# Layer 2's chunked recurrence with tokens on the rows, in two interleaved groups, and its gated output by units of four sequences

## Chip, cores and metric

One Trainium2 chip, of which the kernel uses one core. The metric is the device time of one execution in microseconds (us), the median of several runs. Engines: TensorE (PE; its weight loads are shown apart as PEld), VectorE (DVE), ScalarE (ACT), GpSimd (POOL), SyncE (SP, which here only issues transfers).

## What is computed

Four transformer layers on x of [8, 512, 128], all float32; each is an attention and a feed-forward part. Only layer 2's attention is changed. It is a gated delta rule: for each of 8 sequences and 4 heads a 32x32 state is carried from token to token.

```python
q, k, v = l2norm(silu(conv(q_in))), l2norm(silu(conv(k_in))), silu(conv(v_in))
alpha, beta = sigmoid(.)*0.98 + 0.01, sigmoid(.)
def step(state, inp):                      # one token, every sequence and head
    old   = einsum('bhvk,bhk->bhv', state, kt)
    state = a4*(state - b4*outer(old, kt)) + b4*outer(vt, kt)
    read  = rmsnorm(einsum('bhvk,bhk->bhv', state, qt)).reshape(B, D)
    out   = ot * (read @ W_out + b_out) * ramp
```

The kernel does this by chunks of 32 tokens (CHUNK), 16 per sequence (CHUNKS). Within a chunk the tokens' mutual influence is a triangular 32x32 system per sequence and head. With T its inverse, X = V - A, A = (state read with the chunk's keys), U = T X: the chunk's output is (state read with the queries) + (masked q.k products) U, and the new state is (decayed state) + (keys)^T U.

## The kernel before

`layer2_attention` runs four stages, each its own block with a barrier of all engines behind it; `store` (ChunkStore) carries tensors between them.

`chunk_products` (L2637) works one sequence after the other: projections, convolution, norms, gates, decays, and per chunk the operands of the recurrence. DVE writes them to SBUF with channels on the rows (partitions): `kq` (scaled keys and queries), `ak` (masked products and decayed keys), `vb` (values), `last` (decay over a chunk). The matrices of the triangular systems go from `l_sb` to DRAM by four transfers per sequence on SP's queue (L2684), after DVE's last-but-one operation of a sequence (L2960); the block ends when they have landed.

`invert_chunks` (L2979) loads all 512 systems (one transfer, L3007), inverts them on DVE and POOL at once, and stores them to `t_dram` (L3009).

`chunk_recurrence` (L3029) first loads the inverses with tokens on the rows: 16 transfers each on SP's and ACT's queue (L3057), all awaited by ACT. Then 16 steps in a loop. Sequences form two groups (g) of four. A step has three rounds of matmuls, each for group 0 and then group 1, four matmuls per group and one per sequence: L3084 reads the state with keys and queries, L3091 multiplies by T, L3099 makes output and new state. The four heads of a sequence sit in one 128x128 matrix that is block-diagonal (`sdiag`, `tdiag`, `udiag`), loaded as the weights; the moving operand has 64 or 32 columns. Around them, per group: DVE L3170 makes X and L3174 transposes it; DVE L3184 and ACT L3137 spread U into `udiag`; DVE L3191 adds to the state, L3193 transposes it, L3196 adds the output; DVE L3201 and ACT L3146 spread the state into `sdiag`. ACT also copies the next step's operands (L3113, L3114) and spreads T (L3119).

`gated_output` (L3206) works by sequence, in a loop: ACT copies the outputs (L3275) and squares them (L3276), PE sums over each head's 32 channels (L3235), ACT takes the root (L3278), DVE the reciprocal (L3290), PE turns and expands it (L3241, L3246), DVE multiplies (L3296), PE multiplies by W_out (L3251), DVE adds bias, ramp and gate (L3300, L3302), PE transposes back (L3257), DVE adds to x (L3305). The steps of one sequence wait for each other, and Sqrt and Copy each bring a table load on ACT.

Of the kernel before, what the change touches and what calls it, by code (L numbers as in the profile page):

```python
# [2636 lines left out]
def chunk_products(core, name, A, store, table_rows):  # L2637
# [6 lines left out]
        "k_read", "kdiag_a", "kdiag_v", "prod_ready", "l_ready", "all_read")}  # L2644
    l_saved = core.sem(name + "_l_saved")
    fetched = [core.sem(f"{name}_fetched{i}") for i in range(2)]
    with ExitStack() as ctx:
# [17 lines left out]
        l_sb = sb("l_sb", [P, CHUNKS, CHUNK])  # L2665
# [7 lines left out]
        def _(sp):  # L2673
# [201 lines left out]
        def _(dve):  # L2875
# [34 lines left out]
            def operands_of(b):  # L2910
# [43 lines left out]
                dve.tensor_tensor(store.ak[:, :, b, 32:64], chunks(ktok[:, :]),  # L2954
# [6 lines left out]
                dve.tensor_tensor(store.ak[:, :, b, 0:32], prod[:, :, 32:64], chunks(dec[:, :]), ALU.mult)\  # L2961
# [17 lines left out]
def invert_chunks(core, name, l_dram, t_dram):  # L2979
# [4 lines left out]
    loaded, started, done, saved = (core.sem(f"{name}_{n}") for n in ("loaded", "started", "done", "saved"))  # L2984
    with ExitStack() as ctx:
# [43 lines left out]
def chunk_recurrence(core, name, store, t_dram, o_all):  # L3029

    nc = core.nc
    HB = BATCH // 2
    S = {n: core.sem(f"{name}_{n}") for n in (
        "loaded", "const_ready", "operands", "step_done", "s_ready", "so_ready", "x_ready", "o1_done", "u_ready", "u_diag_a", "u_diag_v",
        "c_ready", "s_turned", "s_diag_a", "s_diag_v")}
    with ExitStack() as ctx:
        sb = lambda n, s, dt=F32: core.sb(name + "_" + n, s, dt, ctx)
        t_all = sb("t_all", [P, BATCH, CHUNKS, CHUNK])  # L3040
        kq, ak = sb("kq", [P, 2, BATCH, 64]), sb("ak", [P, 2, BATCH, 64])
        tdiag = sb("tdiag", [P, 2, BATCH, P])
        state, turned = sb("state", [P, BATCH, RD]), sb("turned", [P, BATCH, RD])
        sdiag, udiag = sb("sdiag", [P, BATCH, P]), sb("udiag", [P, BATCH, P])
        xT, xtok, o1 = sb("xT", [P, BATCH, RD]), sb("xtok", [P, BATCH, RD]), sb("o1", [P, BATCH, RD])
        ps_a = core.ps(name + "_ps_a", [P, 2, 512], ctx=ctx)
        ps_u = core.ps(name + "_ps_u", [P, 2, 512], ctx=ctx)
        ps_c = core.ps(name + "_ps_c", [P, 2, 512], ctx=ctx)
        block = ctx.enter_context(nc.Block())
        of = lambda ps, g, w: ps[:, g, 0:HB * w].rearrange("p (b k) -> p b k", b=HB)  # L3050

        def load(eng, heads_of):

            with eng.Fori(0, BATCH) as b:
                for h in heads_of:
                    dst = t_all[32 * h:32 * h + 32, bass.ds(b, 1), :, :].rearrange("s o c t -> s (o c) t")
                    eng.dma_start(dst, t_dram[bass.ds(b, 1), h].rearrange("o c s t -> s (o c) t")).then_inc(S["loaded"], 16)  # L3057

        @block.sync
        def _(sp):  # L3060
            load(sp, (0, 1))

        @block.gpsimd
        def _(pool):
            pool.memset(sdiag[:, :, :], 0.0)
            pool.memset(udiag[:, :, :], 0.0)
            pool.memset(tdiag[:, :, :, :], 0.0)
            pool.memset(state[:, :, :], 0.0)
            pool.drain()
            pool.sem_inc(S["const_ready"], 1)  # L3070

        @block.tensor
        def _(pe):
            pe.wait_ge(S["const_ready"], 1)
            with pe.Fori(0, CHUNKS // 2) as r:
                for k in range(2):
                    pe.wait_ge(S["operands"], r * 2 + k + 1)
                    for g in range(2):
                        n = 2 * k + g

                        pe.wait_ge(S["s_diag_a"], r * 4 + n + 1)
                        pe.wait_ge(S["s_diag_v"], r * 4 + n + 1)
                        for b in range(HB * g, HB * g + HB):
                            last = pe.matmul(of(ps_a, g, 64)[:, b - HB * g, :], sdiag[:, b, :], kq[:, k, b, :],  # L3084
                                             start=True, stop=True)
                        last.then_inc(S["so_ready"], 1)
                    for g in range(2):
                        n = 2 * k + g
                        pe.wait_ge(S["x_ready"], r * 4 + n + 1)
                        for b in range(HB * g, HB * g + HB):  # L3090
# [983 lines left out]
```

## Time and profile before

| | us |
|---|---|
| three runs | 3016.22, 3008.20, 3011.72; median 3011.72 |
| the profiled execution, its own time | 3013.74 |
| its span | 3012.0 |
| chunk_products, from the first weights used to the barrier | about 200, to 1509.2 |
| invert_chunks | 66, 1509.2 to 1575.2 |
| chunk_recurrence | 182, 1575.2 to 1757.3 |
| gated_output | 98, 1757.3 to 1855.2 |

Over the whole span PE is busy 71%, DVE 56%, ACT 40%, POOL 37%; the granted clock of TensorE is 0.788 of full speed on average. Layer 2's attention from 1310 on is 545 us of it, and what follows (layer 2's feed-forward part, layer 3) starts only when it has ended. Stages are told from each other by the start time, a source line by L and its number. A busy time of PE counts a matmul from its start to its modelled end, so matmuls of a pipelined run overlap in it. "x16" in a row counts instructions: an f32 matmul stands as two, called passes in this text.

### The profile page before, as it was taken

What the parts mean: (1) busy time and instruction counts of PE and PEld (TensorE: products, weight loads), DVE (VectorE), ACT (ScalarE), POOL (GpSimd) and SP (SyncE); (2) the same over time, 40 slices, a digit from 0 to 9 for tenths busy, and PEclk for the clock granted to TensorE, in tenths of its full rate; (3) what the DMA queues carried; (4) which work ended last, traced back from release to release, by engine and by line L of the source; (5) the groups of instructions that cost most, each with busy time, mean ns of one, the idle gap of its engine ahead of it and who ended that gap; (6) DMA issues with size and microseconds to landing.
All of it is one profiled execution on the core that took longest, in us unless ns stands there. A gap on an engine that the chain in (4) does not pass through costs nothing. (4 is left out here: it accounts for less than half of the span.)

```text
span 3012.0 us, 41331 instructions
## 1 busy us (share of the span) xinstructions
PE 2132.0 (71%) x13954; PEld 1302.5 (43%) x13973; DVE 1692.0 (56%) x4286; ACT 1190.8 (40%) x1934; POOL 1106.1 (37%) x1519
## 2 busy tenths in 40 slices
PE   3856362639984999758808975259458889679999
PEld 3430031424442677635508953157324444234444
DVE  5999756246636333358764433643256677455555
ACT  2759230117662133335404544003115556434444
POOL 4758410032211356464060001033353430157676
PEclk9985575759996999967655555559759999789999
DMA  3542110212211055511021000013242321043330
GB/s 82 136 114 84 39 46 3 62 29 35 40 16 34 17 178 181 147 34 32 11 72 16 0 2 0 2 61 99 60 62 50 50 37 22 1 102 62 60 63 11
DMA packets 141663, 161.83 MB, mean 54 GB/s; under 512 B 51018, under 2 KB 111212, under 8 KB 139164
## 3 DMA queue, kind: packets, MB, share of 16 engines
q1 hardware_dynamic: 116636, 113.60, 16.8%
q0 software_dynamic: 14656, 43.15, 5.3%
q10 hardware_dynamic: 10176, 2.62, 0.6%
q8 instruction: 106, 1.74, 0.2%
q14 instruction: 89, 0.73, 0.1%
HBM read 105.70 MB, written 32.97 MB: 46 GB/s over the span
## 5 line engine op out<-in xcount | busy, mean ns | idle before, releaser
L1452 ACT ACTIVATE l3a_pT<-l3a_ps_s 128x1024 f32<-128x1024 f32 x160 | 163.2, 1025 | 119.9 <-PE l3a_ps_s L1338 119.6
L983 ACT ACTIVATE l1a_pT<-l1a_ps_s 128x1024 f32<-128x1024 f32 x160 | 161.6, 1024 | 69.0 <-PE l1a_ps_s L898 67.8
L1324 PE MATMUL l3a_ps_m<-l3a_kT,l3a_qT 57*128 57x384 bf16 (+3 forms) x512 | 130.3, 324 | 64.6 <-DMA l3a_qT<-l3a_mT 25.6
L673 POOL TENSOR_TENSOR l3f_act<-l3f_act,l3f_wb 128x512 f32<-128x512 f32 x128 | 172.2, 1345 | 10.2
L613 ACT ACTIVATE l3f_up<-l3f_ps_u,l3f_b 128x512 f32<-128x512 f32 x128 | 88.0, 687 | 212.9 <-PE l3f_ps_u L564 212.9
L631 DVE TENSOR_SCALAR l3f_gate<-l3f_ps_g,l3f_b 128x512 f32<-128x512 f32 x128 | 96.1, 750 | 126.3 <-PE l3f_ps_g L561 125.9
L561 PE MATMUL l3f_ps_g<-xT,l3f_w 128*128 128x512 f32 x256 | 131.8, 596 | 11.5 <-DMA l3f_wb<-l3f_rows_dram 11.5
L574 PE MATMUL l3f_ps_y<-l3f_act,l3f_w 128*128 128x512 f32 x256 | 131.4, 596 | 0.8 <-POOL l3f_act L673 0.7
L564 PE MATMUL l3f_ps_u<-xT,l3f_w 128*128 128x512 f32 x256 | 131.4, 595 | 0.0
L3846 DVE SCALAR_TENSOR_TENSOR l1f_act<-l1f_ps_u,l1f_w,l1f_gate 128x256 f32<-128x256 f32 x132 | 63.9, 484 | 119.6 <-ACT l1f_gate L3824 119.6
L663 POOL TENSOR_SCALAR l3f_up<-l3f_up 128x512 f32<-128x512 f32 x128 | 78.8, 615 | 131.1 <-ACT l3f_up L613 129.4
L1539 DVE TENSOR_REDUCE l3a_negm<-l3a_ps_m 128x1 f32<-128x512 f32 x128 | 82.4, 685 | 74.0 <-PE l3a_ps_m L1338 73.3
L1351 PE MATMUL l3a_ps_s<-l3a_qT,l3a_kT 60*128 60x128 bf16 (+3 forms) x512 | 120.9, 311 | 0.3 <-ACT l3a_pT L1452 0.3
L3084 PE MATMUL l2r_ps_a<-l2r_kq,l2r_sdiag 128*128 128x64 f32 x256 | 58.3, 423 | 86.2 <-ACTq L3121 86.2
L639 DVE SCALAR_TENSOR_TENSOR l3f_act<-l3f_up,l3f_sig 128x512 f32<-128x512 f32 x128 | 108.5, 848 | 19.1 <-POOL l3f_up L663 17.9
L156 POOL TENSOR_TENSOR l2f_ln_rstd<-l2f_ln_rstd,neghalf 128x4 f32<-128x4 f32 x8 | 8.1, 1008 | 283.0 <-DVE l2f_ln_shift L123 283.0
L3688 POOL DMA_INDIRECT l1f_xs<-l1f_xn_dram,l1f_tok x88 | 87.8, 998 | 44.8 <-issue 27.2
L1338 PE MATMUL l3a_ps_m<-l3a_masks 64*128 64x128 bf16 (+2 forms) x640 | 100.1, 242 | 0.0
L3787 PE MATMUL l1f_ps_g<-l1f_xsT,l1f_w 128*128 128x256 f32 x264 | 84.7, 403 | 19.6 <-DVE l1f_act L3846 15.4
L3824 ACT ACTIVATE l1f_gate<-l1f_ps_g,l1f_w 128x256 f32<-128x256 f32 x132 | 62.6, 474 | 90.6 <-PE l1f_ps_u L3788 89.6
L1396 PE MATMUL l3a_ps_o<-l3a_pT,l3a_vaug 128*32 128x512 f32 (+3 forms) x1024 | 97.3, 454 | 0.7 <-issue 0.5
L1542 DVE TENSOR_REDUCE l3a_bmax<-l3a_ps_m 128x4 f32<-128x512 f32 x128 | 82.3, 685 | 27.3 <-PE l3a_ps_m L1338 26.2
(762 smaller groups left out, 6023.3 us busy)
## 6 DMA issues: line engine op xcount, KB each, us to landing
l3f_wb<-l3f_rows_dram SPq DMA_DIRECT2D x7, 2048.0 KB, 15.2
l0s_x_dram<-l0s_part SPq DMA_DIRECT2D x16, 384.0 KB, 2.6
l2f_w<-L_w SPq DMA_DIRECT2D x8, 768.0 KB, 4.8
l3a_kT<-l3a_part SPq DMA_DIRECT2D x96, 64.0 KB
table_y<-l1f_y SPq DMA_DIRECT2D x44, 128.0 KB, 1.8
l1a_qT<-l1a_q_turned SPq DMA_DIRECT2D x84, 64.0 KB
l3a_qT<-l3a_part SPq DMA_DIRECT2D x84, 64.0 KB
l0f_spread<-l0f_rows_dram SPq DMA_DIRECT2D x8, 512.0 KB
```

What stands on the lines that cost most here:

```text
L561: pe.matmul(ps_g[:, s % 2, :], w1[:, e, c, :], xb, start=True, stop=True).then_inc(S["g_ready"], 1)
L564: pe.matmul(ps_u[:, s % 2, :], w1[:, e, C + c, :], xb, start=True, stop=True).then_inc(S["u_ready"], 1)
L574: last = pe.matmul(ps_y[:, b % 2, :], w2[:, e, c, :], act_out[:, s % RING, :], start=False, stop=end)
L631: dve.tensor_scalar(gate[:, s % RING, :], ps_g[:, s % 2, :], b1[:, e, c:c + 1], 7.0, ALU.add, ALU.min)\
L639: dve.scalar_tensor_tensor(out=act_out[:, s % RING, :], in0=up[:, s % RING, :], scalar=1.0 / SLOPE, in1=sig[:, s % RING, :], op0=ALU.mult, ...
L673: pool.tensor_tensor(act_out[:, s % RING, :], act_out[:, s % RING, :], wb[:, b % 2, e, :], ALU.mult)\
L983: act.activation(pT[:, g % 2, u, :, :], ps_s[:, n % 2, :, :], ACT.Exp, scale=SCALE)\
L1324: pe.matmul(ps_m[:, par, at:at + w], qT6[rows(par, k), i, p, t * P:(t + 1) * P], kT6[rows(par, k), i, p, 0:w], start=(at, p) == items[0][0 ...
L1338: last = pe.matmul(blocks[:, :, cut], masks[rows(par, 64), half, :], src, start=False, stop=True, skip_group_check=True)
L1351: pe.matmul(ps_s[:, n % 2, par, at:at + w], kT6[rows(par, 60), i, p, j * P:(j + 1) * P], qT6[rows(par, 60), i, p, j * P:BLK], start=(p, j) ...
L1396: last = pe.matmul(ps_o[32 * i:32 * i + 32, j * P:BLK], vaug[:, b % 2, j, h, :], pT[:, g % 2, u, i % 2, at:at + BLK - j * P], start=(j == ...
L1452: act.activation(pT[:, g % 2, u, :, :], ps_s[:, n % 2, :, :], ACT.Exp, scale=SCALE)\
```

## The change

In `chunk_products` the keys, products and values are written to a buffer `akv` with tokens on the rows (the values after one more DVE transpose), saved to DRAM in 12 transfers per sequence on SP's queue, after the four of `l_sb`. `invert_chunks` loads them back, 8 transfers behind its own load, in the arrangement: rows = 4 sequences x 32 tokens. `chunk_recurrence` is written out without a loop; its matmuls use parts of TensorE's array: weights of 128 rows x 32 columns (reads of the state; four such side by side), 32x32 (T and the products; four on the diagonal), 32 rows x 128 columns (new state). X and U need no transpose and no spreading. The inverses come in four parts (128 transfers, all on SP). POOL scales the state, ACT copies the output and squares it, DVE sums the squares. `gated_output` takes all norms at once and then works by 8 units (a group of four sequences x 128 tokens), pipelined, with two buffers of everything.

```diff
 chunk_products, sync:
-                sp.wait_ge(l_saved, b * 64 + 64)
+                sp.wait_ge(S["all_read"], b + 1)
+                for n in range(3):
+                    for h in range(RHEADS):
+                        at = n * P + 32 * h
+                        sp.dma_start(store.akv_dram[b, :, :, at:at + 32].rearrange("c s k -> s c k"),
+                                     akv[32 * h:32 * h + 32, b % 2, n, :, :]).then_inc(akv_saved[b % 2], 16)
...
 chunk_products, vector:
-                dve.tensor_tensor(store.vb[:, :, b, :], chunks(qkv_s[:, u, V, :]), chunks(beta[:, :]), ALU.mult)\
+                dve.tensor_tensor(vb[:, :], qkv_s[:, u, V, :], beta[:, :], ALU.mult)\
                    .then_inc(S["k_read"], 1)
                 dve.transpose(ktok[:, :], kq_n[:, 0, :])
-                dve.drain()
+                if b >= 2:
+                    dve.wait_ge(akv_saved[u], 16 * 12 * (b // 2))
+                dve.drain()
+                dve.transpose(akv[:, u, VB, :, :].rearrange("p c k -> p (c k)"), vb[:, :])
...
 invert_chunks, sync:
+            for b in range(BATCH):
+                rows = slice(32 * (b % 4), 32 * (b % 4) + 32)
+                sp.dma_start(store.akv[rows, b // 4, :, :], store.akv_dram[b].rearrange("c s k -> s c k"))\
+                  .then_inc(operands_loaded, 16)
...
 chunk_recurrence:
+        def load(eng, seqs):
+            for i in range(CHUNKS // PART):
+                for b in seqs:
+                    for h in range(RHEADS):
+                        eng.dma_start(t_all[row4(b % 4), b // 4, PART * i:PART * i + PART, h, :],
+                                      t_dram[b, h, PART * i:PART * i + PART].rearrange("c s t -> s c t")).then_inc(t_loaded[i], 16)
...
+            for c in range(1, CHUNKS - 1):          # POOL
+                for g in range(2):
+                    pool.wait_ge(S["state_ready"], 2 * (c - 1) + g + 1)
...
+                    for h in range(RHEADS):
+                        rows = row4(h)
+                        last = pool.tensor_tensor(scaled[rows, mine, :], sdiag[rows, mine, 32 * h:32 * h + 32],
...
+            def read_state(c, g):
+                if c:
+                    pe.wait_ge(S["state_ready"], 2 * (c - 1) + g + 1)
+                for i in range(4):
+                    last = pe.matmul(ps[row4(i), BANK_A + g, COL_A:COL_A + P], store.kq[:, c, HB * g + i, 0:32],
+                                     sdiag[:, HB * g + i, :], start=True, stop=True)
...
+                for i in range(4):
+                    pe.matmul(ps[row4(i), BANK_O + g, 0:P], store.kq[:, c, HB * g + i, 32:64], sdiag[:, HB * g + i, :],
...
+            def solve(c, g):
+                if c % PART == 0 and g == 0:
+                    pe.wait_ge(t_loaded[c // PART], 16 * BATCH * RHEADS)
+                pe.wait_ge(S["x_ready"], 2 * c + g + 1)
+                for h in range(RHEADS):
+                    for i in range(4):
+                        last = pe.matmul(ps[row4(i), BANK_A + g, COL_U + 32 * h:COL_U + 32 * h + 32],
+                                         t_all[row4(i), g, c, h, :], x[row4(i), g, 32 * h:32 * h + 32],
...
+            def write_state(c, g):
+                pe.wait_ge(S["u_ready"], 2 * c + g + 1)
+                if c < CHUNKS - 1:
+                    n = 2 * c + g
+                    if n:
+                        pe.wait_ge(S["state_ready"], n)
+                    for i in range(4):
+                        last = pe.matmul(ps[:, BANK_C + i, 0:P], of(KD, c)[row4(i), g, :], u[row4(i), g, :],
...
+                for h in range(RHEADS):
+                    for i in range(4):
+                        cols = slice(32 * h, 32 * h + 32)
+                        last = pe.matmul(ps[row4(i), BANK_O + g, cols], of(AQ, c)[row4(i), g, cols], u[row4(i), g, cols],
...
+            for c in range(CHUNKS):
+                for stage in (read_state, solve, write_state):
                     for g in range(2):
+                        stage(c, g)
...
 vector, for every c: x of both groups, sum_squares(c - 1) of both, u of both, then per group
+                        for h in range(RHEADS):
+                            rows, cols = row4(h), slice(32 * h, 32 * h + 32)
+                            last = dve.tensor_tensor(sdiag[rows, mine, cols], scaled[rows, mine, :],
+                                                     ps[rows, BANK_C:BANK_C + 4, cols], ALU.add)
+                        last.then_inc(S["state_ready"], 1)
...
 gated_output, tensor:
+            for n in range(UNITS + 2):
+                if n < UNITS:
+                    turn_o(n)            # 4 transposes, after POOL's multiply by the norms
+                if 1 <= n <= UNITS:
+                    multiply(n - 1)      # w_out, 128x512
+                if n >= 2:
+                    turn_y(n - 2)        # 4 transposes
```

## Rows read from the trace of the kernel before

**Rows 1.** Stages by windows: window, length, busy (count) of PE, PEld, DVE, ACT, POOL, PEclk, DMA share, GB/s

```profile
1310.00:1509.10 199.10, 161.70 (x680) 111.64 (x680) 143.86 (x319) 94.44 (x131) 65.73 (x83) 0.75 0.13 25
1509.10:1575.20 66.10, 0.00 (x0) 0.00 (x0) 45.83 (x62) 0.00 (x0) 46.10 (x65) 0.50 0.16 64
1575.20:1590.80 15.60, 0.00 (x0) 0.02 (x1) 0.00 (x0) 2.69 (x6) 3.59 (x4) 0.50 0.87 135
1590.80:1757.30 166.50, 165.18 (x768) 164.99 (x768) 81.10 (x320) 87.62 (x250) 0.00 (x0) 0.50 0.00 0
1757.30:1855.20 97.90, 59.55 (x184) 38.88 (x184) 26.78 (x50) 32.16 (x42) 0.00 (x0) 0.50 0.01 1
```

**Rows 2.** Timeline of a recurrence step: start, duration, engine, line, instruction, count

```profile
1662.98 3.49 PEld L3084 LDWEIGHTS l2r_ps_a<-l2r_kq,l2r_sdiag 128*128 128x128 f32 x16
...
1669.76 3.53 PEld L3099 LDWEIGHTS l2r_ps_c<-l2r_ak,l2r_udiag 128*128 128x128 f32 x16
...
1673.30 3.49 PEld L3084 LDWEIGHTS l2r_ps_a<-l2r_kq,l2r_sdiag 128*128 128x128 f32 x16
```

**Rows 3.** Timeline of chunk_products: a run of full passes at full clock

```profile
1471.26 3.59 PE L2752 MATMUL l2p_ps<-xT,l2p_w_taps 128*128 128x512 f32 x8
```

**Rows 4.** Timeline of the gated output, from one sequence's multiply to the next's

```profile
1803.54 0.69 DVE L3296 TENSOR_TENSOR l2g_on<-l2g_o_s,l2g_ps 128x512 f32<-128x512 f32 x1 [1.19 <-PE l2g_ps L3246]
...
1804.28 2.07 PE L3251 MATMUL l2g_ps<-l2g_on,l2g_w_out 128*128 128x512 f32 x2 [0.78 <-DVE l2g_on L3296]
1804.33 1.28 ACT L3275 ACT_TABLE_LOAD   x1 [6.62 <-DVE l2g_on L3296]
...
1809.98 0.79 DVE L3300 TENSOR_SCALAR l2g_y<-l2g_ps,l2g_b_out,l2g_ramp 128x512 f32<-128x512 f32 x1
...
1811.68 1.11 PE L3257 MATMUL l2g_ps<-ident,l2g_y 128*128 128x128 f32 x4 [1.95 <-DVE l2g_y L3302]
...
1814.83 0.69 DVE L3296 TENSOR_TENSOR l2g_on<-l2g_o_s,l2g_ps 128x512 f32<-128x512 f32 x1 [1.19 <-PE l2g_ps L3246]
```

**Rows 5.** Layer 0 on part-arrays: PE timeline; then two windows, columns as rows 1

```profile
65.33 2.95 PE L2069 MATMUL l0a_ps<-ident,l0a_qT 64*32 64x64 f32 x144 [0.52 <-ACT l0a_qT L2193]
...
117.77 0.39 PE L2087 MATMUL l0a_ps<-l0a_land,xT 102*128 102x128 bf16 x4
118.08 0.96 PE L2101 MATMUL l0a_ps<-l0s_phi,l0s_vaug 128*32 128x128 f32 x16
...
65.00:78.00 13.00, 10.50 (x512) 10.01 (x512) 1.00 0.18 41
...
118.00:119.00 1.00, 1.00 (x20) 0.53 (x17) 1.00 (x4) 0.81 (x1) 0.72 (x3) 0.64 0.96 221
```

**Rows 6.** Recurrence by lines: busy us, mean ns | idle before, releaser

```profile
L3184 DVE COPY l2r_udiag<-l2r_ps_u 32x128 f32<-32x128 f32 x64 | 18.0, 281 | 29.7 <-PE l2r_ps_u L3091 29.2
...
L3170 DVE TENSOR_TENSOR l2r_xT<-l2a_vb,l2r_ps_a 128x128 f32<-128x128 f32 x32 | 9.2, 288 | 46.5 <-PE l2r_ps_a L3084 46.5
L3129 ACT ACTIVATE l2r_o<-l2r_ps_a 128x128 f32<-128x128 f32 x32 | 8.9, 278 | 45.0 <-DVE l2r_xtok L3174 45.0
```

**Rows 7.** By lines, a DVE transpose and a POOL multiply; last, POOL in the inversion's timeline

```profile
L2949 DVE STREAM_TRANSPOSE l2p_ktok<-l2p_kq_n 128x512 f32<-128x512 f32 x8 | 5.6, 706 | 0.0
...
L673 POOL TENSOR_TENSOR l3f_act<-l3f_act,l3f_wb 128x512 f32<-128x512 f32 x128 | 172.2, 1345 | 10.2
...
1521.28 0.58 POOL L2997 TENSOR_TENSOR l2i_outer_p<-l2i_l,l2i_t 128x135 f32<-128x135 f32 x1
```

**Rows 8.** Transfers: L2684's issues (ns); sizes and landing of two; L3729's landings

```profile
L2684 SPq DMA_DIRECT2D l2a_l_dram<-l2p_l_sb x32: 303/492/542, 1342.8 to 1506.8; - x32
...
l2a_l_dram<-l2p_l_sb SPq DMA_DIRECT2D x32, 64.0 KB, 2.0
l2i_l<-l2a_l_dram SPq DMA_DIRECT2D x1, 2048.0 KB, 8.0
...
DMA to landing us min/median/max: 4.4/4.8/6.0
```

More of the change, by code:

```diff
@@ L2644, in chunk_products @@
         "k_read", "kdiag_a", "kdiag_v", "prod_ready", "l_ready", "all_read")}
+    AQ, KD, VB = range(3)
+    akv_saved = [core.sem(f"{name}_akv_saved{i}") for i in range(2)]
     l_saved = core.sem(name + "_l_saved")
@@ L3046, in chunk_recurrence @@
[L3046 to L3057 removed]
+        t_all = sb("t_all", [P, 2, CHUNKS, RHEADS, CHUNK])
@@ L3230, in _ @@
         @block.tensor
         def _(pe):
-            def squares(b):
-                pe.wait_ge(S["squared"], b + 1)
-                for t in range(TPB):
-                    last = pe.matmul(ps[:, 0, t * RHEADS:(t + 1) * RHEADS], sq[:, t * P:(t + 1) * P], ones4[:, :],
-                                     start=True, stop=True)
-                last.then_inc(S["ss_ready"], 1)
-            def turn_norms(b):
-                pe.wait_ge(S["recip_ready"], b + 1)
-                pe.transpose(ps[0:16, 0, P:2 * P], r[:, :], core.ident[:, :]).then_inc(S["r_turned"], 1)
@@ L3262, in _, with turn_o @@
-            pe.wait_ge(S["loaded"], 80)
-            squares(0)
-            turn_norms(0)
-            expand_norms(0)
-            with pe.Fori(0, BATCH - 1) as b:
-                sequence(b, True)
-            sequence(BATCH - 1, False)
+            def turn_o(n):
+                pe.wait_ge(S["normed"], n + 1)
+                if n >= 2:
+                    pe.wait_ge(S["o_copied"], n - 1)
+                for c in range(PART):
+                    last = pe.transpose(ps_o[:, n % 2, c * P:(c + 1) * P], on[:, n % 2, c * P:(c + 1) * P], core.ident[:, :])
+                last.then_inc(S["o_turned"], 1)
@@ new lines, in multiply, with turn_y @@
+            def multiply(n):
+                pe.wait_ge(S["o_copied"], n + 1)
+                if n >= 2:
+                    pe.wait_ge(S["gated"], n - 1)
+                pe.matmul(ps_y[:, n % 2, :], w_out[:, :], onT[:, n % 2, :], start=True, stop=True).then_inc(S["y_ready"], 1)
+            def turn_y(n):
+                pe.wait_ge(S["gated"], n + 1)
+                if n >= 2:
+                    pe.wait_ge(S["added"], n - 1)
+                for i in range(HB):
+                    last = pe.transpose(ps_t[:, n % 2, i * P:(i + 1) * P], y[:, n % 2, i * P:(i + 1) * P], core.ident[:, :])
+                last.then_inc(S["y_turned"], 1)
@@ L3307, in _, with add @@
+            def add(n):
+                g, q = split(n)
+                dve.wait_ge(S["y_turned"], n + 1)
+                xr = x_by_tile[:, g, q, :, :]
+                dve.tensor_tensor(xr, xr, tiles(ps_t[:, n % 2, :]), ALU.add).then_inc(S["added"], 1)
             dve.memset(epsb[:, :], 1e-6)
-            dve.wait_ge(S["ramp_exp"], 1)
             dve.drain()
-            dve.sem_inc(S["o_normed"], 1)
-            norms(0)
-            with dve.Fori(0, BATCH - 1) as b:
-                sequence(b, True)
@@ L3314, in _ @@
-            sequence(BATCH - 1, False)
+            dve.sem_inc(S["eps_ready"], 1)
+            dve.wait_ge(S["root_ready"], 1)
+            flat = r[:, :, :, :].rearrange("p c g h -> p (c g h)")
+            dve.reciprocal(flat, flat).then_inc(S["recip_ready"], 1)
+            dve.wait_ge(S["ramp_ready"], 1)
+            dve.wait_ge(S["loaded"], 48)
+            for n in range(UNITS + 1):
+                if n < UNITS:
+                    gate(n)
+                if n:
+                    add(n - 1)
```

320 lines of the change are left out of this document (128 added, 192 removed).

## The prediction

> **What bounds the kernel now.** First the windows by stage: behind chunk_products come 66 us of inversion, 182 of recurrence (15.6 of loading, 166.5 of steps) and 98 of gated output [rows 1]. No other stage runs beside them, so a microsecond saved there is one saved at the end; what the change does not touch keeps its time.
>
> In the recurrence PE is the bound: 165.2 of 166.5 us, at a granted clock of 0.50 [rows 1]. The timeline tells of what. A step is 1673.30 - 1662.98 = 10.32 us, three rounds of eight matmuls, each 16 passes in about 3.5 us, that is 0.22 us a pass, and the weight loads lie end to end for just as long [rows 2]. A pass with 512 moving columns takes (3.59 - 0.17)/8 = 0.43 us at full clock [rows 3] (0.17 being the tail behind the last pass), so 0.86 at half, 0.21 per 128 columns, and 0.11 for the 64 that L3084 moves. The 0.22 is therefore the load of 128 f32 columns of weights, three quarters of them zeros of the block diagonal. PE is not limited by arithmetic but by loading zeros.
>
> In the gated output nothing is full: PE 60 of 98 us, DVE 27, ACT 32 [rows 1]. One sequence takes 1814.83 - 1803.54 = 11.29 us, as a chain: multiply 2.07, two table loads of 1.28 among the norms, gate, transposes 1.11, add [rows 4]. It is a latency.
>
> **The recurrence, step by step.** Its part-arrays are new here, but layer 0 has near relatives. Sixteen passes of 128x32 weights with 128 moving columns, four side by side, took 0.96 us while the clock was mostly halved (mean 0.64) [rows 5]: four passes deep x 0.21 + tail 0.17 = 1.02 at half clock, so the four run at once. That is `read_state`: 0.43 until the state product has streamed, 0.17 of tail, 0.43 more for the output part. For the 32x32 matmuls the nearest is L2069, 64x32 weights: 144 passes in 2.95 us, 20 ns each at clock 1.00 [rows 5]. One round of T (32 passes) is then 0.65 us, plus tail. Weights of 32 rows x 128 f32 columns are shown nowhere; bounded below by four running at once, 2 x 0.21 + 0.17 = 0.6 us, above by loads in turn as today, 8 x 0.22 + 0.17 = 1.9 [rows 2]. I take 0.6, since every part-array in the trace does overlap.
>
> DVE's operations on 128 elements a row cost 0.28 to 0.29 [rows 6]: X 0.29, U 0.28, the sum of squares 0.29 (taken as X), the state update 4 x 0.29 = 1.16. A hop from engine to engine costs about 0.05: L3296 ends at 1804.23, L3251 starts at 1804.28 [rows 4].
>
> Now one step, T0 being the end of group 0's update on DVE. `write_state` of group 1 waits for it (the banks are shared), so PE: 0.05 + 0.6, then DVE's update of group 1 until 1.85. PE meanwhile goes on with the products (0.65) and group 0's reads, is free at 2.0, and reads group 1's state by 2.6; X of group 1 is done at 2.93. T of group 0 starts when PE has issued the second reads, 2.86, and ends at 3.67; DVE, after two sums of squares, gives U at 3.99. T of group 1 is issued until 4.15, so new state 0: 4.15 to 4.75, update to 5.95. The period is 5.95 us. Between differently shaped parts PE may drain: L2101 starts 0.08 us before the end of the group ahead of it (117.77 + 0.39) [rows 5], where passes of one shape overlap by the tail of 0.17. So about 0.1 a change, of which two to three lie on this path: 6.2 us.
>
> The Trainium skill ("TensorEngine Tiling (Array Packing)", Tiling Modes, Key Properties) says that changing the mode, not just the tile, drains the engine. The start at 118.08 agrees with a small drain; by the row the sum holds 0.1 a change, and free changes would make it 5.95.
>
> Beside it: DVE's own work is 4.0 us a step (8 x 0.29 for updates, 2 each of X, U, sums). POOL scales four slices of 128 elements a group, at 0.58 each by a POOL multiply of 135 elements [rows 7], 2.3 us a group, 4.6 a step. Group 0's is wanted 4.8 after its state is ready: hidden while the period stays above 4.6. Below that POOL binds. ACT has 4 x 0.28 = 1.1 us.
>
> Start: all inverses now go over SP's queue, 32 transfers per part. At 0.49 each [rows 8] the first part is issued in 15.7 us and lands 2.0 later [rows 8]; T of chunk 0 starts 18 us into the stage. The next parts follow every 15.7 us, four steps need 25, so they are hidden (a period under 3.9 would uncover them). From that T to the last one 15 x 6.2 = 93, then U, products, ACT's copy and square, last sum: 3.7. Stage: 18 + 93 + 3.7 = 114.7 against 15.6 + 166.5 = 182.1 [rows 1]: **-67.4**.
>
> **The gated output.** A unit on PE at half clock: 4 transposes 0.9 (1.11 less the tail), the multiply 1.7 (2 x 0.86), 4 transposes 0.9 [rows 4]: 3.5 us. Everything else fits under it: POOL's multiply 1.35 [rows 7], ACT's copy at most 4 x 0.28 = 1.1 [rows 6], DVE 0.79 + 0.69 + 0.69 and a drain, 2.5 [rows 4]; every wait is on something at least one unit old. First unit: root, reciprocal, up to three table loads of 1.28 [rows 4], multiply, transpose, copy, product, gate, transpose, add, together 12.2, and 1 of block edges. 12.2 + 7 x 3.5 + 1 = 37.7 against 97.9: **-60.2**.
>
> **What is paid ahead.** DVE has one more transpose per sequence, 0.71 [rows 7], and is busy 144 of 199 us there [rows 1]; seven of eight on the path, **+5.0** (bounds 0 and 5.7). SP issues 16 transfers a sequence instead of 4, 8 us where a sequence takes (1506.8 - 1342.8)/7 = 23 [rows 8], so DVE's new wait on `akv_saved` is for transfers two sequences old. Only behind the last sequence do twelve issues lie open before the barrier: 12 x 0.49 = **+5.9** [rows 8]. In the inversion eight loads (6.3 MB) are queued behind the 2 MB load that everything waits for, 8.0 us [rows 8]. Layer 2's feed-forward issues two 768 KB loads within 0.5 us, and landings of that line go from 4.4 to 6.0 us [rows 8], which looks like one after the other: **+1** (bounds: 0, and +24 if all nine shared equally, (2.1 + 6.3)/2.1 x 8.0 - 8.0). They then have 50 us of inversion to land in.
>
> **Sum.** 3013.74 - 67.4 - 60.2 + 5.0 + 5.9 + 1 = 2898.0 us in the profiled execution, which lay 2.0 above the median of the runs: **2896 us**.
>
> **Rivals.**
> (a) The clock rises. PE would stream most of the time instead of loading; the stretches of dense passes run at 1.00 [rows 3, 5], against it speaks 0.50 in both stages now [rows 1]. Passes halve, DVE's updates stay: the same walk gives a period of 5.2 (18 + 78 + 3.5 = 99.5, -82.6) and a unit of 2.5 by DVE (29.5, -68.4): 2873 us.
> (b) The parts of different rows take turns. With loads of 32x128 in turn, both new-state rounds on the path grow by 1.3, a period of 8.7: stage 18 + 130.5 + 3.7 = 152.2, 2933 us. If instead the 32x32 matmuls that write one bank take turns, T and products cost 32 x 0.053 = 1.7 us each, PE alone has 2 x (0.86 + 1.7 + 0.43 + 1.7) = 9.4, with drains 9.9 a step: 18 + 148.5 + 5 = 171.5, 2953 us. Against it: L2069 also writes one bank from two row halves, with two column parts in each; taking turns it would need 144 x 0.053/2 = 3.8 us and took 2.95 [rows 5]. The Trainium skill says what this rival rests on (same page, Restrictions and Gotchas): different row tiles cannot access the same PSUM bank simultaneously. The row at 65.33 speaks against that.
> (c) Slower than before: no overlap of parts at all. A step has 176 passes: 48 of 128 columns and 128 of 32, one by one 48 x 0.21 + 128 x 0.053 = 17 us. Stage 18 + 255 + 13 = 286, +104: 3067 us. It decides from a period of 13.9 us (79 ns a pass), where the recurrence gives back all that the gated output brings. L2069's passes come every 20 ns [rows 5].
> (d) It doesn't do what it says: transfers govern, the operands come late in the inversion (+24) and first inverses by 0.64 an issue (+5): 2925 us.
>
> **Chances.** Forecast 0.50 (2880 to 2915), (a) 0.20, (b) 0.20, (c) 0.04, (d) 0.06. The range 2864 to 2956 leaves out (c) and tails. Within 0.3% (9 us), which is about what a measurement of this kernel can tell from no change, lies almost nothing: faster 0.94, same 0.02, slower 0.04.
>
> **What the profile after would show.** Right: steps of 6.2 us with PE idle between rounds, `read_state` 1.0 us for 16 passes, T 0.65 + 0.17, DVE's updates the longest piece (4 x 0.29), recurrence stage near 115 us, gated units every 3.5 us with PE without a pause, clock 0.50 in both, twelve more SP issues ahead of the inversion. Wrong: a cadence of 53 ns or more among 32x32 passes (b, c), 0.22 among the 32x128 (b), a window at clock 1.00 (a), the first T later than 18 us after the barrier or the inversion starting more than 9 us after it (d), or a PE that waits for POOL's scaled state.

## The result, and the profile after

| | before | after |
|---|---|---|
| median of the runs, us | 3011.59 (3008.2 to 3016.2, 4 runs) | 2880.2 (2873.9 to 2884.2, 4 runs) |
| ratio | | 0.9561, 95% interval 0.9539 to 0.9582 |
| profiled execution / its span | 3013.74 / 3012.0 | 2880.43 / 2878.7 |

The kernel is 131 us faster. The forecast was 2896, the range 2864 to 2956; the time lies at the lower edge of what the forecast called its own (2880 to 2915), towards rival (a), the risen clock (2873). It is inside by 0.2 us, and that is luck: the clock rose in both stages, and the gated output went rival (a)'s way and not the forecast's.

The windows by stage of the kernel after, with the columns of [rows 1]. The third ends with the first T of the recurrence:

```profile
1310.00:1517.70 207.70, 159.84 (x680) 108.72 (x680) 147.89 (x327) 94.35 (x131) 65.54 (x83) 0.75 0.32 54
1517.70:1584.60 66.90, 0.00 (x0) 0.00 (x0) 45.55 (x62) 0.00 (x0) 45.56 (x64) 0.50 0.64 157
1584.60:1600.98 16.38, 1.94 (x32) 1.39 (x32) 0.58 (x2) 0.00 (x0) 1.20 (x2) 0.50 0.22 33
1600.98:1692.50 91.52, 71.91 (x2768) 53.86 (x2768) 57.95 (x214) 14.14 (x64) 44.06 (x112) 0.76 0.13 21
1692.50:1720.50 28.00, 18.33 (x80) 10.58 (x80) 18.97 (x27) 7.95 (x12) 8.95 (x8) 0.86 0.02 3
```

Against [rows 1]: the recurrence went from 182.1 to 107.9 us (-74.2), the gated output from 97.9 to 28.0 (-69.9). Paid ahead of them: +8.5 to the end of chunk_products (1509.2 to 1517.7) and +0.8 in the inversion. Everything else is +1.5, which makes the 133.3 of the two spans. The granted clock is no longer 0.50 in either stage: 0.76 from the first T on, 0.86 in the gated output.

PE's timeline at half clock (start, duration, engine, line, count), from one read of group 0's state to the next:

```profile
1605.56 0.66 PE L3105 MATMUL l2r_ps<-l2r_sdiag,l2a_kq 128*32 128x128 f32 x8
...
1607.43 1.08 PE L3121 MATMUL l2r_ps<-l2r_x,l2r_t_all 32*32 32x32 f32 x64
1608.49 0.81 PE L3133 MATMUL l2r_ps<-l2r_u,l2a_akv 32*128 32x128 f32 x8
...
1610.69 0.81 PE L3133 MATMUL l2r_ps<-l2r_u,l2a_akv 32*128 32x128 f32 x8 [0.81 <-DVE l2r_sdiag L3189]
...
1612.02 0.66 PE L3105 MATMUL l2r_ps<-l2r_sdiag,l2a_kq 128*32 128x128 f32 x8
```

A step takes 6.46 us at clock 0.50, where it took 10.32 [rows 2]. Every round overlaps its parts: the 64 passes of T for both groups take 1.08, (1.08 - 0.17)/64 = 14 ns each. Two things are to be seen: PE's wait for group 0's update (0.81), and how small a round of T is beside it. A step at full clock, with VectorE's update:

```profile
1629.80 0.43 PE L3105 MATMUL l2r_ps<-l2r_sdiag,l2a_kq 128*32 128x128 f32 x8
...
1631.35 0.75 PE L3121 MATMUL l2r_ps<-l2r_x,l2r_t_all 32*32 32x32 f32 x64
...
1632.80 1.18 DVE L3189 TENSOR_TENSOR l2r_sdiag<-l2r_scaled,l2r_ps 32x128 f32<-32x128 f32 x4 [0.33 <-PE l2r_ps L3133]
...
1634.12 0.50 PE L3133 MATMUL l2r_ps<-l2r_u,l2a_akv 32*128 32x128 f32 x8 [1.00 <-DVE l2r_sdiag L3189]
...
1634.93 0.42 PE L3105 MATMUL l2r_ps<-l2r_sdiag,l2a_kq 128*32 128x128 f32 x8
```

It takes 5.13 us, since VectorE's part (1.18 for a group's update) does not shrink with the clock and PE waits 1.00 for it. PE's waits over the steps (line, waited for: us in total, times, longest):

```profile
PE l2r_ps L3133 <- DVE l2r_sdiag L3189: 12.9, 15, 1.0
PE l2r_ps L3105 <- DVE l2r_sdiag L3189: 2.3, 7, 0.3
PE l2r_ps L3121 <- issue: 1.7, 3, 0.9
PE l2r_ps L3139 <- issue: 0.8, 2, 0.5
```

The gated output at full clock, VectorE and GpSimd from the timeline; against [rows 4] a unit of four sequences' tokens comes every 2.09 us (1705.27 to 1707.36), where one sequence took 11.29:

```profile
1705.27 0.81 DVE L3289 TENSOR_SCALAR l2g_y<-l2g_ps_y,l2g_b_out,l2g_ramp 128x512 f32<-128x512 f32 x1
...
1706.15 0.69 DVE L3291 TENSOR_TENSOR l2g_y<-l2g_y,l2a_og 128x512 f32<-128x512 f32 x1
...
1707.36 0.81 DVE L3289 TENSOR_SCALAR l2g_y<-l2g_ps_y,l2g_b_out,l2g_ramp 128x512 f32<-128x512 f32 x1
...
1708.07 1.05 POOL L3229 TENSOR_TENSOR l2g_on<-xT,l2g_r 128x512 f32<-128x512 f32 x1 [0.32 <-PE l2g_ps_o L3241]
1708.24 1.43 DVE L3291 TENSOR_TENSOR l2g_y<-l2g_y,l2a_og 128x512 f32<-128x512 f32 x1
```

In these rows VectorE has no gap; it is the bound. The last row is the same multiplication at twice its time: it began 0.17 us after POOL's and ended 0.55 after it. With two such collisions among the eight units the mean unit is 2.23 us.

The issues of SP (ns: min/median/max, first and last start), which answer to [rows 8]:

```profile
L2687 SPq DMA_DIRECT2D l2a_l_dram<-l2p_l_sb x32: 302/498/513, 1343.5 to 1508.6; - x32
...
L2692 SPq DMA_DIRECT2D l2a_akv_dram<-l2p_akv x96: 303/507/1370, 1345.5 to 1515.2; - x96
```

The last save of `l_sb` is issued 1.8 us later than before (1508.6 against 1506.8), and the inversion starts 9.1 us behind it where it started 2.3 behind: +6.8 for the twelve issues.

### The profile page after: what moved, and what is told of

The parts are those of the page before. It is cut to its first block and busy times, and to the rows that moved or that the text cites. A ratio compares the mean times of both kernels' runs of the same rounds, so it can differ in the third digit from the quotient of the medians.

```text
span 2878.7 us, 44520 instructions
## 1 busy us (share of the span) xinstructions
PE 2000.5 (69%) x15882; PEld 1162.5 (40%) x15901; DVE 1666.1 (58%) x4167; ACT 1090.9 (38%) x1713; POOL 1158.1 (40%) x1637
## 3 DMA queue, kind: packets, MB, share of 16 engines
q10 hardware_dynamic: 1728, 1.57, 0.4%
q8 instruction: 127, 2.08, 0.3%
## 5 line engine op out<-in xcount | busy, mean ns | idle before, releaser
L639 DVE SCALAR_TENSOR_TENSOR l3f_act<-l3f_up,l3f_sig 128x512 f32<-128x512 f32 x128 | 108.1, 845 | 14.0 <-POOL l3f_up L663 13.1
L1542 DVE TENSOR_REDUCE l3a_bmax<-l3a_ps_m 128x4 f32<-128x512 f32 x128 | 82.2, 684 | 28.4 <-PE l3a_ps_m L1338 27.3
L920 PE MATMUL l1a_ps_o<-l1a_pT,l1a_vaug 128*32 128x512 f32 (+3 forms) x1024 | 94.8, 444 | 0.0
L1338 PE MATMUL l3a_ps_s<-l3a_masks 64*128 64x128 bf16 (+2 forms) x640 | 92.9, 232 | 0.0
```

What stands on the lines that cost most here:

```text
L639: dve.scalar_tensor_tensor(out=act_out[:, s % RING, :], in0=up[:, s % RING, :], scalar=1.0 / SLOPE, in1=sig[:, s % RING, :], op0=ALU.mult, ...
L1338: last = pe.matmul(blocks[:, :, cut], masks[rows(par, 64), half, :], src, start=False, stop=True, skip_group_check=True)
```

## The experiments

Lengths "from first to last T" are read from the starts of the T round's matmuls (L3121 and its like) and leave out the load ahead. For the kernel after it is 1601.0 to 1690.0, 89.0 us: 15 steps and the last round itself, 5.90 us a step from round to round (1600.98 to 1689.43). Where the groups stand half a step apart the same length holds 15.5 steps. The in-turn and the two-queue run below leave the steps as they are and have 89.9 and 89.8 us, so under 1 us can be chance. Each such length comes from the one profiled execution of its run.

### The order of passes among the tiles

```diff
-                for h in range(RHEADS):
-                    for i in range(4):
+                for i in range(4):
+                    for h in range(RHEADS):
```

in T and in the products: the same passes, tile by tile.

> The same passes as in the changed kernel, but in the round of T and in the products the four heads of one tile come one behind the other, where they had gone round the four tiles. Theory (the tiles overlap, which is what gives a 32x32 pass its 14.5 ns): each pass then takes its 32 columns in 4 float32 passes alone, 0.053 us at half and 0.027 us at full clock for a set of four, so that the T round of both groups goes from 1.07 us to between 1.7 (full) and 3.4 us (half) and the products likewise; stage of the recurrence 107.9 -> 138 to 158 us, total +30 to +50 us. Rival (PE is limited by how fast it can be handed instructions, and the order doesn't matter): T round 1.07 us still, total within 3 us of the changed kernel's 2880.

Measured 2920.5 us, ratio 0.9681 (0.9664 to 0.9698). A T round in the timeline, and the window from first to last T:

```profile
1653.91 2.31 PE L3121 MATMUL l2r_ps<-l2r_x,l2r_t_all 32*32 32x32 f32 x64
```

```profile
1604.00:1730.90 126.90, 125.28 (x2705) 107.82 (x2707) 57.56 (x211) 13.35 (x60) 43.92 (x112) 0.50 0.10 15
```

(2.31 - 0.17)/64 = 33 ns a pass against 14, first to last T 126.9 us against 89.0. The overlap of tiles is what makes the small passes cheap, and it needs neighbours in PE's queue that use different tiles. The step is then bound by PE (125 of 127 us busy), and the clock stayed at 0.50 throughout. So the 38 us are two things: at 0.50 in both kernels a step went from 6.45 us to 8.33, 28 us in fifteen steps, and most of the other 10 are the higher clock that the kernel after had from 1620 on.

### The gated output's units one after the other

```diff
-            for n in range(UNITS + 2):
-                if n < UNITS:
-                    turn_o(n)
-                if 1 <= n <= UNITS:
-                    multiply(n - 1)
-                if n >= 2:
-                    turn_y(n - 2)
+            for n in range(UNITS):
+                turn_o(n)
+                multiply(n)
+                turn_y(n)
```

> The gated output's TensorE does the first turn, the multiplication and the second turn of one unit before the next unit's first turn; nothing else differs. Theory (units lie over each other on four engines, and that is most of the stage's gain): a unit is then its whole chain, turn 0.43 to 0.9, copy 0.7, multiplication 0.85, gating 1.5, turn 0.43 to 0.9, with hops 4.2 to 5 us against 2.1 now, less what the next unit's POOL multiplication does ahead: stage 28.0 -> 44 to 56 us, total +16 to +28 us. Rival (the gain came from the smaller amount of work per token, fewer norm products and 2 table loads in place of one per head, and the order matters little): +0 to +6 us.

Measured 2913.6 us, ratio 0.9659 (0.9640 to 0.9679). One unit on the timeline, add to add, and the stage by its window:

```profile
1715.39 0.68 DVE L3295 TENSOR_TENSOR x<-x,l2g_ps_t 128x512 f32<-128x512 f32 x1
...
1718.18 2.08 PE L3248 MATMUL l2g_ps_y<-l2g_onT,l2g_w_out 128*128 128x512 f32 x2 [0.69 <-ACT l2g_onT L3275]
...
1721.79 0.68 DVE L3295 TENSOR_TENSOR x<-x,l2g_ps_t 128x512 f32<-128x512 f32 x1
```

```profile
1699.30:1755.80 56.50, 32.57 (x80) 16.39 (x80) 17.90 (x26) 7.95 (x12) 8.33 (x8) 0.52 0.01 1
```

A unit takes 6.40 us instead of 2.1 to 2.8, and the stage 29.6 us more (last sum of squares to last add 56.1 against 26.5). The expectation's 16 to 28 was short because it priced PE at full clock: with pauses between its passes the clock stayed at 0.52, and the multiplication took 2.08 instead of 1.02. So laying the units over each other brings 30 of the stage's 70 us; the other 40 are left for fewer, larger units without norm products and with two table loads, which no run takes apart.

### The first inverses on two queues

```diff
-            load(sp, range(BATCH))
+            load(sp, (0,), range(HB))
+            load(sp, range(1, CHUNKS // PART), range(BATCH))
...
         def _(act):
+            load(act, (0,), range(HB, BATCH))
```

> The inverses of the first four chunks, 32 loads issued by SP one after the other at 0.46 to 0.57 us each, are issued half by SP and half by ScalarE's queue. Theory (the first T waits for the issuing): the first T comes 16 x 0.46 = 7.4 us earlier, at 9 us into the recurrence instead of 16.4, and the total falls by 7 us to about 2873. Rival (the transfers themselves set the time, or issuing on two queues at once slows each): first T at 13 to 16 us, total within 3 us.

Measured 2878.8 us, ratio 0.9548 (0.9531 to 0.9565): from the total it can't be told from the kernel after. The group of T by lines (busy us, mean ns | idle before, releaser):

```profile
L3122 PE MATMUL l2r_ps<-l2r_x,l2r_t_all 32*32 32x32 f32 x1024 | 15.8, 221 | 6.7 <-DMA l2r_t_all<-l2a_t_dram 5.8 <-issue 0.9
```

The wait for the inverses is 5.8 us instead of 13.1; the first read of the state starts at 1588.1 and the first T at 1595.9, 7.8 us later, where it was 15.0. From that read to the last sum the stage takes 99.5 us against 106.3, -6.8, as the theory says. (The stages ahead of it ended 2.1 us later in this profiled execution, so its span fell by 4.2 only.) Issuing set the start.

### The groups half a step apart

PE does: read of S (this group), new state (the other), T (this), products (the other), read of S for the output (this); VectorE: sum, X (this), update (the other), U (this).

```diff
-                for stage in (read_state, solve, write_state):
-                    for g in range(2):
-                        stage(c, g)
+            for m in range(2 * CHUNKS + 1):
+                read_state(*now)
+                write_state(*prev)
+                solve(*now)
+                products(*prev)
+                read_output(*now)
```

> The two groups stand half a step apart: TensorE does read of S (group now), new state (group before), T (now), products (before), read of S for the output (now); VectorE does X, the other group's state update, U. No bank, tile or operation differs. Theory (the step is one chain: update of group 0 1.17 us, new state of group 1 0.5, update of group 1 1.17, X 0.29, T of both, U, new state, as the 1.0 us waits of TensorE for VectorE's updates show): with the halves apart the chain is bound by VectorE's 4.1 us of work plus hops, so a step of 5.88 us falls to 4.4 to 5.2 us and the stage by 10 to 20 us; total about 2864. Rival 1 (changes of tile shape, twice as many per step, cost more than the overlap gives): step 6 to 6.5 us, total 2882 to 2890. Rival 2 (TensorE itself is the bound, at 73.8 us busy of 107.9): step within 0.2 us of 5.88.

Measured 2875.5 us, ratio 0.9531 (0.9515 to 0.9547), an interval that overlaps the kernel after's a little. PE's waits over the steps:

```profile
PE l2r_ps L3143 <- issue: 5.6, 6, 1.8
PE l2r_ps L3114 <- issue: 2.9, 2, 1.9
PE l2r_ps L3123 <- issue: 2.9, 5, 1.2
PE l2r_ps L3105 <- DVE l2r_sdiag L3190: 1.7, 8, 0.2
```

The waits for VectorE's update went from 15.2 us to 1.7, as meant, but first to last T only from 89.0 to 84.2, a step from 5.90 to 5.43. None of the three theories had the reason: 12 us in which PE waits for nothing that the profile shows. Those pauses are regular. Two stretches from pause to pause by windows, the first of nine blocks and the second of one, and two pauses on PE's timeline:

```profile
1615.90:1651.38 35.48, 29.42 (x1139) 20.71 (x1139) 25.16 (x90) 5.35 (x24) 19.23 (x49) 0.81 0.20 31
1623.03:1627.03 4.00, 3.48 (x126) 2.29 (x126) 3.25 (x13) 0.89 (x4) 2.75 (x8) 1.00 0.18 28
```

```profile
1631.12 0.54 PE L3143 MATMUL l2r_ps<-l2r_u,l2a_akv 32*32 32x32 f32 x23 [1.82 <-issue]
...
1678.25 0.18 PE L3143 MATMUL l2r_ps<-l2r_u,l2a_akv 32*32 32x32 f32 x1 [1.80 <-issue]
```

A block is about 127 matmuls and as many weight loads (1139 of each in the nine), and takes 3.9 us; the pauses fall at its end, though not at every one. The page of either kernel has a queue for instructions among its DMA queues (packets, MB, share of 16 engines):

```profile
q8 instruction: 127, 2.08, 0.3%
```

127 packets for PE's 15882 matmuls and 15901 loads is 250 of them and 16.4 KB a packet, and the packets follow PE's count: 131 where the small passes below add 480 matmuls and as many loads, 123 where the halved products take 512 of each away. Read in windows of 0.25 us, one such packet starts at 1612.75, 1617.0, 1620.5, 1624.5, 1628.5, 1633.0, 1637.0, 1640.5, 1645.0 and 1648.75, and where PE pauses it goes on 2.5 to 3.1 us behind the start of one (1628.5, then 1631.12). PE runs out of instructions. The transfers of the inverses are not what holds the packets up: the last is issued at 1659.0, and behind it come five more pauses, 3.4 to 4.1 us apart, one of them the 1.80 above. The Trainium skill ("Runtime: NRT & Kernel Launch", Instruction fetch mechanics) has the blocks: 16 KiB, 256 instructions, which this trace agrees with; that crossing a block's end is "mostly hidden" it does not agree with here, at 12 us of 84.

### A large pass as filler

```diff
+                    if g:
+                        pe.matmul(ps[:, BANK_A + 1, 256:512], core.ident, <128x256 of x>)
                     if n:
                         pe.wait_ge(S["state_ready"], n)
```

> The changed kernel with one more TensorE pass set per step: 128x256 float32 columns into an unused part of a bank, in the place where TensorE waits 1.0 us for VectorE's update of group 0 ahead of group 1's new state. It takes 0.43 us at full and 0.85 us at half clock and so lies within the wait. Theory (the granted clock alternates between 0.50 and 1.00 with how much TensorE does, and a step costs 6.45 us at the one and 5.13 at the other): with the filler the clock stays at 1.00 after its first rise, so the mean step falls from 5.88 to 5.2-5.4 us and the stage by 8 to 11 us, total about 2870. Rival 1 (the filler doesn't move the clock): stage within 2 us. Rival 2 (the extra work is itself late, and delays the new state at half clock): +0.2 to +0.4 us a step, total +3 to +6 us.

Measured 2878.2 us, ratio 0.9539 (0.9521 to 0.9558), which can't be told from the kernel after. First to last T by windows, and the longest of PE's waits:

```profile
1603.10:1689.20 86.10, 72.52 (x2741) 51.11 (x2745) 56.71 (x211) 13.37 (x60) 43.93 (x112) 0.91 0.14 23
```

```profile
PE l2r_ps L3135 <- issue: 2.9, 2, 1.7
```

The clock did rise, from 0.76 to 0.91, not to 1.00, and the stage fell by 2.9 us, not by 8 to 11. The rise by itself would be worth an estimated (0.91 - 0.76)/0.5 x 1.33 x 15 = 6.0 us, 1.33 being 6.46 less 5.13; the pauses for instructions grew from 2.5 to 5.8 us and took half of it back. The theory is right that the clock rises, and wrong on how far and on the time.

### More small passes in the same place

The same edit with 16 passes of 32x32 (32 matmuls) for the one large pass.

> The changed kernel with 16 more 32x32 passes (32 matmul instructions) a step, into an unused part of a bank, in the place where TensorE waits 1.0 us for VectorE's update of group 0; by the rows of the T round they take 0.45 to 0.65 us, inside the wait. Theory (TensorE's instructions come in blocks of 16 KB, 128 matmuls and their loads, and in the half-step kernel no block took less than about 4.0 us, so that 176 matmuls cost at least 5.5 us a step): 208 matmuls then cost 1.63 blocks, 6.5 us a step against 5.74 now, first T to last T 89 -> 99 to 103 us, pauses that wait for nothing of 10 us or more in all, total +9 to +13 us. Rival (the wait takes them in, as it did the one large pass set of the filler, and the pauses are chance): within 3 us of the changed kernel.

Measured 2892.2 us, ratio 0.9596 (0.9574 to 0.9618).

```profile
1605.60:1700.70 95.10, 77.08 (x3184) 58.96 (x3184) 57.16 (x211) 13.36 (x60) 43.93 (x112) 0.77 0.13 21
```

```profile
PE l2r_ps L3138 <- DVE l2r_sdiag L3194: 5.1, 9, 1.1
PE l2r_ps L3144 <- issue: 4.7, 6, 1.4
```

First to last T is 95.1 us, +6.1, with 9.3 us of pauses against 2.5: less than the 10 to 14 expected, and not the rival's nothing. PE is busy longer with the large filler (0.70 us at full, 1.22 at half clock) than with these (0.47 and 0.63); yet the one with two instructions more gains, and the one with 32 costs. 128 matmuls now take 95.1 / (3184 / 128) = 3.8 us, so what a block costs is somewhat under the 4.0 that the expectation took. It is a mean over some 25 blocks in a row: short stretches go faster, as layer 0's 512 of each in 13.0 us [rows 5], 3.25 us per 128.

### Fewer instructions in the half-step kernel

```diff
             def products(c, g):
-                for h in range(RHEADS):
+                for h in range(2):
```

> The half-step kernel with the output's products for two heads of four (it leaves out the other two), so TensorE gets 144 in place of 176 matmul instructions a step, and VectorE's chain is the same. Theory (the half-step kernel is bound by how fast TensorE's instructions are fetched: one block of 16 KB, 128 matmuls and their loads, each 3.9 us): the step falls by 0.18 x 5.35, to 4.4-4.6 us, or to VectorE's bound of 4.4 us. Rival (TensorE's work or VectorE's chain is the bound, and the pauses are a part of it that more cover would hide): the products save 0.24 us a group at most, none of it in VectorE's chain, so the step falls by 0 to 0.4 us, with pauses of 12 us in all still there.

One execution: 2872.6 us, span 2870.9 (2875.9 in the half-step kernel).

```profile
1604.30:1681.10 76.80, 66.83 (x2241) 42.62 (x2245) 58.73 (x211) 13.37 (x60) 43.91 (x112) 0.79 0.16 24
```

```profile
PE l2r_ps L3105 <- DVE l2r_sdiag L3190: 3.8, 11, 0.4
PE l2r_ps L3123 <- DMA l2r_t_all<-l2a_t_dram: 2.7, 2, 2.3
PE l2r_ps L3143 <- issue: 1.2, 2, 0.7
PE l2r_ps L3123 <- issue: 1.2, 1, 1.2
```

First to last T 76.8 us, 4.95 a step, 7.4 less in all than the half-step kernel, though no wait of VectorE's chain was shortened. 9.8 of the 12.2 us of pauses went. The step did not come down to 4.4 to 4.6. At 4.4 us a block the fetch no longer binds; 2.7 us went to a new wait, for the second quarter of the inverses, whose last transfer SP issued at 1622.8, when PE had done the four steps from 1604.3 on and wanted it; and PE's own 66.8 of 76.8 us at clock 0.79 is most of the rest.

### Narrow weights in the kernel before

```diff
-   last = pe.matmul(of(ps_u, g, RD)[:, b - HB * g, :], tdiag[:, k, b, :], xtok[:, b, :],
+   last = pe.matmul(of(ps_u, g, RD)[0:32, b - HB * g, :], tdiag[:, k, b, 0:32], xtok[:, b, :],
```

> The kernel before with the round of T given weights of 32 columns in place of 128 (it leaves out three of the four heads of U; the rest runs on zeros there). Theory (the full 128-column weights, loaded for 32 moving columns, are what a round of 16 passes costs 3.5 us for): the round falls from 3.5 to about 1 us, the step from 10.32 to 7.7-8.2 us, the recurrence by 34 to 42 us. Rival (the step is set by VectorE's and ScalarE's work between the rounds): the step falls by less than 0.5 us, the stage by under 8 us.

One execution: 3011.9 us, within the 3007.8 to 3022.4 of the kernel before in the same series, so no change that can be told. One step in the timeline of PE's weight loads:

```profile
1664.62 3.49 PEld L3084 LDWEIGHTS l2r_ps_a<-l2r_kq,l2r_sdiag 128*128 128x128 f32 x16
1668.24 0.50 PEld L3091 LDWEIGHTS l2r_ps_u<-l2r_xtok,l2r_tdiag 128*32 128x32 f32 x8
1669.18 0.51 PEld L3091 LDWEIGHTS l2r_ps_u<-l2r_xtok,l2r_tdiag 128*32 128x32 f32 x8 [0.44 <-DVE l2r_xtok L3176]
1671.23 3.49 PEld L3099 LDWEIGHTS l2r_ps_c<-l2r_ak,l2r_udiag 128*128 128x128 f32 x16 [1.54 <-ACT l2r_udiag L3137]
1674.72 3.60 PEld L3084 LDWEIGHTS l2r_ps_a<-l2r_kq,l2r_sdiag 128*128 128x128 f32 x16
```

The round's loads fell from 3.5 to 1.0 us, which proves what they were made of. The step fell from 10.32 to 10.10: PE now waits 1.54 us for ScalarE, which has `kq` and `ak` to copy ahead of U's diagonal, and 0.44 for VectorE's transpose. Under a PE that was busy without a gap lay a chain just as long, through ScalarE and VectorE and through PE's two other rounds (7.0 of the 10.1 us). What narrowing those two as well would bring no run shows. The theory was right on the price and wrong on the step.

### Four edits together

The half-step order; the first inverses on two queues; of the last twelve saves six on ScalarE's queue; and in the gated output

```diff
-                dve.tensor_scalar(y[:, n % 2, :], ps_y[:, n % 2, :], b_out[:, 0:1], ramp[:, 0:1], ALU.add, ALU.mult)
-                dve.drain()
-                dve.tensor_tensor(tiles(y[:, n % 2, :]), tiles(y[:, n % 2, :]), og_by_tile[:, g, q, :, :], ALU.mult)
+                act.activation(t[:, n % 2, :], ps_y[:, n % 2, :], ACT.Identity, scale=ramp[:, 0:1], bias=bias[:, 0:1])
+                dve.tensor_tensor(tiles(y[:, n % 2, :]), tiles(t[:, n % 2, :]), og_by_tile[:, g, q, :, :], ALU.mult)
```

> The changed kernel with four edits together: the half-step order (-5 us), the first inverses on two queues (-7), the last six saves of the projections issued by ScalarE's queue while SP issues the other six (the 12 take 6.55 us now: -3.3), and the gated output's bias and ramp applied by ScalarE (0.6 to 0.8 us), which leaves VectorE 1.5 us a unit in place of 2.2 (unit 2.1 to 1.7, -3). Sum -18 us: total about 2862. Rival (what is gained ahead of the gated output is given back to the clock and to the instruction fetch): 2868 to 2876.

Measured 2861.7 us (2858.5 to 2863.0, 5 runs), ratio 0.9487 (0.9472 to 0.9502), the fastest of all.

```profile
1594.90:1677.10 82.20, 67.98 (x2720) 46.90 (x2723) 59.02 (x211) 13.36 (x60) 43.93 (x112) 0.85 0.15 24
...
1680.80:1704.60 23.80, 17.86 (x80) 10.63 (x80) 12.02 (x20) 14.17 (x20) 10.07 (x8) 0.78 0.02 3
```

The sum was right, its parts less so. From read of the state to first T 7.6 us against 15.0; first to last T 82.2 against 89.0 (-6.8, where -5 was expected), the tail behind it +1.1; last sum to last add 23.4 against 26.5, with an add every 1.8 us. The saves brought 1.1 instead of 3.3: SP's six issues took 5.21 us, 0.87 each, where twelve on one queue had taken 6.55. With the inverses the two queues did not slow each other (9 issues in 4.10 and 4.22 us, 0.46 each).

## Why the prediction was right or wrong

**What bounds the kernel before**: right for the price of a pass (the narrow weights take 0.06 us each), incomplete for the stage. "PE is the bound" suggests that relieving PE alone would pay. For the round of T it didn't: 2.5 us less of PE a step gave 0.2, since ScalarE's copies and VectorE's transpose came to the fore. The change also removes the diagonal copies, the transposes and the copies of operands from the other engines; which of these the step needed isn't shown one by one. The prediction's sum was not hurt, since its walk of the new step ran over all engines.

**The step**: the walk was nearly right at the clock that it assumed, 6.2 us against 6.46. Its terms: `read_state` 0.43 + 0.65 as said; T 14 ns a pass against 20; the 32x128 round 0.81 at half and 0.50 at full clock, where 0.6 was taken between 0.6 and 1.9; updates 1.17 as said; POOL's slice 0.39 against 0.58. A round of another shape started 0.07 us before the end of the 32x128 passes (1609.23) and of the products (1605.56), where passes of one shape overlap by 0.17: 0.1 a change, as said. (The start behind T's, 1608.49, waited for U and says nothing of it.) The Trainium skill's sentence that a mode change drains ("TensorEngine Tiling (Array Packing)", Tiling Modes, Key Properties) agrees, and the drain is small.

**The clock**: the step that failed. The prediction held both stages at 0.50, with rival (a) at 0.20. In the recurrence the clock was 0.50 for the first 20 us of steps and then went between its two levels, 1.2 and 2.4 GHz (0.81, 1.00, 0.83, 0.90, 0.67, 0.75, 0.83 in stretches of 10 us); in the gated output it reached 1.00. Steps took 6.46 us at the one and 5.13 at the other, close to what the forecast (6.2) and rival (a) (5.2) had; the mean of 5.90 lies between them. The prediction had read 0.50 off the old stages and kept it for rebuilt ones.

**The start of the stage**: 16.4 us to the first T against 18; 32 issues set it, as said, and the two-queue run shows it. The later parts did not follow every 15.7 us: they took 18.0 to 20.2 (32.6, 52.8 and 72.0 us at their last issues, the first 14.6). Four steps of 5.90 still covered them; the prediction's threshold of 3.9 for the period was too low, as the wait in the halved-products run shows, where the first four steps took 18.6.

**The gated output**: 28.0 us against 37.7, the largest miss, -9.7. It was sized as PE's at half clock, 3.5 us a unit. At full clock VectorE binds, 2.09 us a unit without a collision, 2.23 in the mean (2.5 in rival (a), 29.5 us in all). That POOL's multiply and VectorE's could slow each other was in no term of the sum. The in-turn run shows the overlap of units and the clock working together, 29.6 us.

**What is paid ahead**: +8.5 against +10.9. The twelve issues cost 6.8 (5.9 said). VectorE's eight transposes take 5.7 us as said, but the last sequence came 1.8 us later, not 5.0: most lie in gaps. The inversion's +0.8 answers to the +1.

**The rivals**: (a) is about half true. (b) didn't happen: 14 ns a pass with four rows of tiles writing one bank, into different partitions of it; what the rival rested on does not hold for these matmuls. The tile-order run shows the like for the passes of one tile in a row: 33 ns a pass, under the rival's 53, and +38 us. (c) and (d) didn't happen; nothing waited for the operands' transfers, and of the inverses only the first part was waited for.

In numbers, the profiled execution came out 17.6 us below the prediction's 2898.0: recurrence -6.8, gated output -9.7, chunk_products -2.4, inversion -0.2, the rest +1.5.

**Open.** The wait of group 1's new state for group 0's update (12.9 us in all) could not be removed by other banks, since all eight are in use; it was removed by order only. What raises and lowers the clock within the recurrence isn't settled: one large pass more a step raised it, passes that kept PE busy 125 of 127 us tile by tile left it at 0.50.

## What to carry to other kernels

An engine without a gap is a bound, but ask what lies just under it: take the load away in thought and walk the chain that is left, before you expect the whole of it back. Count instructions, not only microseconds, when a change replaces few large passes by many small ones: here 128 matmuls with their loads took at least 3.8 us in the mean over the stage, in every run, and both a higher clock and a shorter chain ran into that. And price a rebuilt stage at both levels of the clock, since it need not keep the old one: here it rose to 0.76 and 0.86, while with the same passes in another order it stayed at 0.50 (tile order, recurrence) and 0.52 (in turn, gated output).

## What the runs showed of the hardware

- TensorE's instructions arrive in packets of 16.4 KB, some 250 matmuls and loads. The runs with 176 to 208 matmuls a step took 3.8 to 4.2 us a block, with pauses of up to 1.9 us at its end; with 144 (4.4 us a block) the pauses nearly vanished.
- 32x32 passes in alternating tiles: 64 in 1.08 us at half clock, 14 ns each, and in 0.75 us at full; in one tile after the other 2.31 us at half clock, 33 ns each.
- VectorE's 128x512 multiply of two SBUF inputs took 0.69 us alone and 1.43 when POOL's multiply (1.05) had begun just ahead of it. The Trainium skill ("SBUF — State Buffer", SBUF: two separate sides) calls the port pair that both use an exclusive lock; 1.05 - 0.17 + 0.69 = 1.57 would be waiting for all of it, the row has 1.43. Another, begun 0.10 us after POOL's, took 1.50 (1.64 for all of it); and POOL's took 1.57 when VectorE's had begun 0.03 us ahead of it.
- Issues on two queues at once: 0.46 us each for the inverses, 0.87 (SP) and 0.75 (ScalarE) for the saves, on the same two queues.
